# Two-layer graph network: the first layer's one-hots in batches of four groups instead of eight

## Chip, core and metric

One Trainium2 chip, one of its cores. The metric is the device time of one launch in microseconds (us). The kernel before took 1563.71 us, the median of three runs (1562.94 to 1566.05).

## What is computed

There are 6250 nodes with 128 features and 106250 edges `src -> dst`, sorted by `dst`. Cut to what matters:

```
# layer 0
att  = sigmoid(x[src] @ W_att[:d] + x[dst] @ W_att[d:] + b_att)
agg  = segment_sum((x[src] @ W_msg + b_msg) * att, dst)
h    = GRU(agg, x)                       # three gates of x @ W_hh.T and agg @ W_ih.T
x    = layernorm(x + batchnorm(h))
# layer 1
new  = x @ W_node.T + segment_sum(edge_attr, dst) @ W_in.T + segment_sum(edge_attr, src) @ W_out.T + glob + bias
x    = layernorm(x + new)
```

## The kernel before

The engines run their own instruction lists and meet at semaphores. Five strands matter.

**Panels (layer 0's sum over edges).** Targets are taken 5 at a time (`WT`); such a group has at most 128 edges, which lie one to a partition. Four groups are a unit (`UNIT`, 20 targets), seven units a panel (140 targets); there are 45 panels and 315 units. For each group two one-hot matrices are wanted: `lo_hot` (edges by the low 7 bits of the source, 128 columns) and `q_hot` (edges by high bits of the source and target in the group, 245 columns, padded to 246). TensorE multiplies them (`count`, L1345), four products for a unit, which gives how often each source meets each target. VectorE multiplies these counts into the unit's part of a panel of sigmoids (`weigh`, L975), which ScalarE has made (L561), and TensorE multiplies the finished panel by the table of messages (`sum_panel`, L1354).

The one-hots are made by VectorE in `find_hots(k)` (L963), for `BATCH` = 8 groups (two units) at a time: one comparison for `q_hot`, one for `lo_hot`. Both write bf16 and read two operands, both in SBUF: a row of numbers, and the edges' codes, each held twice side by side and broadcast. Batches alternate between two buffers. In VectorE's list a batch stands before `weigh(n)` of each even unit n, for the two units after the next, so there are 158 batches.

**Sums by target (layer 1).** Edge features come in 104 chunks of 1024 rows, by a transfer that SyncE issues (`load`, L398) into a ring of five slots `ea`. VectorE makes a one-hot (L981), TensorE sums (`sum_in`, L1268), VectorE adds (L991). Chunk c stands at unit 3.65 (c - 4) in both lists; the last 13 are placed among the steps of the GRU.

**Scattering by source (layer 1).** GpSimd writes each chunk's rows to HBM, sorted by source, with 8 indirect transfers of 128 rows (L530), 832 in all. They read their row numbers from `scatter_all`, which VectorE makes for four chunks at a time (L787 to L854). SyncE loads chunk c when the slot's 8 scatters (of chunk c - 5) have landed and the sum of chunk c - 5 is made:

```
            def load_next(c):
                s = c % EA
                sp.wait_ge(scattered[s], 16 * TPC * (c // EA))
                sp.wait_ge(in_summed, c - EA + 1)
                load(c)
```

**GRU.** When the panels are done, the 25 steps of the GRU run on all three compute engines. Then VectorE counts what did not fit anywhere (L1065 to L1078), every engine takes or skips a branch on that number, and VectorE signals `general_done` (L1138).

**Gathering back (the rest of layer 1).** SyncE waits for `general_done` and for all 832 scatters, then loads the sorted rows by windows (L459, L463). VectorE makes one-hots (L1147), TensorE sums (L1438), and layer norms and stores follow.

Of the kernel before, what the change touches and what calls it, by code (L numbers as in the profile page):

```python
# [6 lines left out]
ALU = mybir.AluOpType  # L7
# [7 lines left out]
P = 128  # L15
# [21 lines left out]
UNIT = 4  # L37
# [4 lines left out]
BATCH = 2 * UNIT  # L42
# [17 lines left out]
def gnn_two_layers(nc, x, xT, src, dst, edge_attr, W_msg, b_msg, W_att, b_att, W_ihT, b_ih, W_hhT, b_hh,  # L60
# [32 lines left out]
    with ExitStack() as ctx:  # L93
# [615 lines left out]
        def _(dve):  # L709
            v = nc.vector  # L710
# [42 lines left out]
            for h in range(2):  # L753
                last = v.tensor_copy(src_t[:, :, 4 * h:4 * h + 4].rearrange("p c j -> p j c"), turned[0][:, h])
# [19 lines left out]
            for h in range(2):  # L774
                last = v.tensor_copy(rel[:, 0:NC, 4 * h:4 * h + 4].rearrange("p c j -> p j c"), turned[1][:, h])
# [180 lines left out]
            def find_hots(k):  # L956
                first = k * BATCH
                dve.wait_ge(group_kept, first // P + 1)
                if k >= 2:
                    dve.wait_ge(c_ps, 2 * (k - 1))  # L960
                for o, no, of_edges in ((q_hot[k % 2], q_no, q_all), (lo_hot[k % 2], lo_no, lo_all)):
                    pairs = no.shape[1] // 2
                    last = v.tensor_tensor(o.rearrange("p w (q t) -> p w q t", t=2),  # L963
                                           no.rearrange("p (q t) -> p q t", t=2).unsqueeze(1).to_broadcast([P, BATCH, pairs, 2]),
                                           of_edges[:, first:first + BATCH].unsqueeze(2).to_broadcast([P, BATCH, pairs, 2]), ALU.is_equal)
                last.then_inc(hots_made, 1)


# [29 lines left out]
            for c in range(SUMS_BEFORE):  # L998
                find_in(c)
                if c >= 1:  # L1000
                    add_in(c - 1)
            keep_group(0)
            find_hots(0)
            find_group(1)
            for c in sums_at.get(0, []):
                find_in(c)
                add_in(c - 1)
            for n in range(NUNITS):
                if n == 1:
                    keep_group(1)  # L1010
                if n - 2 in groups_at:
                    keep_group(groups_at[n - 2])
                if n % 2 == 0 and n // 2 + 1 < -(-NUNITS // 2):
                    find_hots(n // 2 + 1)
                weigh(n)
                for c in sums_at.get(n + 1, []):
                    find_in(c)
                    add_in(c - 1)
                if n in groups_at:
                    find_group(groups_at[n])  # L1020
                for at, part_of_quad in ((n, find_hits), (n - 1, count_hits), (n - 3, find_ranks), (n - 4, sum_ranks), (n - 5, find_rows)):
                    if at in quads_at:
                        part_of_quad(quads_at[at])
# [59 lines left out]
            with dve.If(dve.value_load(n_left_i[0:1, 0:1], min_val=0, max_val=4 * E) > 0):  # L1083
# [16 lines left out]
                with dve.Fori(0, NC) as c:  # L1100
# [8 lines left out]
                    with dve.Fori(0, NB) as b:  # L1109
# [9 lines left out]
                        for acc, bank in ((acc_x, g_x_ps), (acc_in, g_in_ps), (acc_out, g_out_ps)):  # L1119
                            last = v.tensor_tensor(acc[:, bass.ds(b * P, P)], acc[:, bass.ds(b * P, P)], bank, ALU.add)  # L1120
# [386 lines left out]
```

## Time and profile before

| | before |
|---|---|
| median of 3 runs | 1563.71 us |
| the profiled execution, own time | 1561.96 us |
| its span, first to last instruction | 1560.1 us |
| busy TensorE / VectorE / ScalarE / GpSimd | 1314.4 / 1230.1 / 771.8 / 973.1 us |
| panels, about | 88 to 1062 us |
| GRU, about | 1092 to 1200 us |
| scatters (GpSimd), about | 38 to 1247 us |
| gathering back, from | 1248 us |

The chain that ended last is followed back from the last instruction. In the rows `by_src<-ea_all,scatter_all` is a scatter of 128 rows, `hots_all<-tab_all` a one-hot comparison of this change, `panels<-panels,ps` a `weigh`. The forms give partitions x elements of one partition, 128x1968 for 8 x 246 and 128x1024 for 8 x 128.

### The profile page before, as it was taken

Reading aid. Unit: us, or ns where it says so; the run is one execution under the profiler, and the core shown is the slowest. Engines: PE = TensorE matmul, PEld = TensorE weight load, DVE = VectorE, ACT = ScalarE, POOL = GpSimd, SP = SyncE. Lnnn points to the kernel's source line nnn. Section 1 sums busy time; section 2 is a strip of 40 time slices with the busy share of each in tenths; the row PEclk is TensorE's granted clock in tenths of the full one; section 3 lists DMA queues with packets and bytes.
Section 4 is the critical chain, followed back from the end, with each engine's and each line's share of the span. In section 5 each row is a group of like instructions: output and inputs, shape, how many; then the busy total and the mean of one; then the engine's idle time right before and its main releaser. Section 6 shows DMA issues by size and latency. Waiting matters only on the chain.

```text
span 1560.1 us, 28581 instructions
## 1 busy us (share of the span) xinstructions
PE 1314.4 (84%) x10341; PEld 1236.7 (79%) x10341; DVE 1230.1 (79%) x2140; ACT 771.8 (49%) x2467; POOL 973.1 (62%) x964
## 2 busy tenths in 40 slices
PE   2679899989989998988989998896887267889986
PEld 2668889988888898887988888886776267889986
DVE  9679999999989999978998899891566144677765
ACT  0077677767767777766766677660222000112112
POOL 2778788888788888887887888777777700000000
PEclk9859999999999999999999999998898589999999
DMA  5397555555556543333333333336432166667764
GB/s 175 91 230 177 148 136 137 152 135 141 141 144 159 136 129 102 93 96 98 103 96 105 100 94 108 96 107 233 132 107 91 56 227 214 220 223 230 242 214 134
DMA packets 224418, 224.29 MB, mean 144 GB/s; under 512 B 21372, under 2 KB 196866, under 8 KB 223762
## 3 DMA queue, kind: packets, MB, share of 16 engines
q1 hardware_dynamic: 182644, 151.52, 34.0%
q0 software_dynamic: 27264, 57.60, 11.9%
q10 hardware_dynamic: 14366, 13.30, 3.6%
q8 instruction: 84, 1.38, 0.4%
q14 instruction: 60, 0.49, 0.1%
HBM read 133.25 MB, written 89.09 MB: 143 GB/s over the span
## 4 chain that ended last, share of the span: by engine, by line
POOL 57%; issue 17%; PE 12%; DMA 6%; DVE 5%; SPq 1%; ACT 0%; POOLq 0%; DVEq 0%
POOL by_src L530 54%; PE ps L1438 9%; DMA ea_all<-by_src 6%; DVE hot L1147 2%; POOL ea_all L506 2%; PE ps L1312 1%; SPq L418 1%; PE ps L1298 1%; PE ps L1461 1%; PE ps L1459 1%; PE ps L1460 1%; SPq L420 1%; POOL fetched_src L499 0%; POOL fetched_dst L497 0%; DVE col L725 0%
## 5 line engine op out<-in xcount | busy, mean ns | idle before, releaser
L530 POOL DMA_INDIRECT by_src<-ea_all,scatter_all x832 | 912.9, 1097 | 259.6 <-issue 239.1
L561 ACT ACTIVATE panels<-b_ring,table_all 128x140 f32<-128x140 f32 x2205 | 680.2, 397 | 278.6 <-PE ps L1354 278.6
L1354 PE MATMUL ps<-panels,table_all 128*128 128x140 f32 x4410 | 586.3, 288 | 22.0 <-ACT agg_ring L571 22.0
L1354 PEld LDWEIGHTS ps<-panels,table_all 128*128 128x128 f32 x4410 | 554.9, 194 | 28.5 <-issue 26.7
L975 DVE TENSOR_TENSOR panels<-panels,ps 128x980 f32<-128x980 f32 x315 | 363.9, 1166 | 63.9 <-PE ps L1345 35.2
L963 DVE TENSOR_TENSOR hots_all<-tab_all 128x1968 bf16<-128x1968 bf16 (+1 forms) x316 | 280.8, 928 | 0.0
L1268 PE MATMUL ps<-hot,ea_all 128*128 128x72 f32 x1664 | 226.0, 295 | 43.2 <-DVE acc_in L991 24.2
L1268 PEld LDWEIGHTS ps<-hot,ea_all 128*128 128x128 f32 x1664 | 216.5, 211 | 57.8 <-issue 33.7
L1345 PE MATMUL ps<-hots_all 128*128 128x245 bf16 x1260 | 188.1, 274 | 45.9 <-DVE panels L975 45.6
L1438 PE MATMUL ps<-hot,ea_all 128*128 128x128 f32 x1176 | 145.6, 282 | 62.0 <-DVE hot L1147 56.1
L1438 PEld LDWEIGHTS ps<-hot,ea_all 128*128 128x128 f32 x1176 | 138.5, 196 | 68.6 <-DVE hot L1147 30.0
L1147 DVE TENSOR_TENSOR hot<-ps,ea_all 128x1536 f32<-128x1536 f32 x49 | 86.1, 1757 | 123.9 <-DMA ea_all<-by_src 98.3
L1345 PEld LDWEIGHTS ps<-hots_all 128*128 128x128 bf16 x1260 | 119.8, 100 | 70.2 <-issue 56.9
L659 ACT ACTIVATE table_all<-ps 128x128 f32<-128x128 f32 x49 | 13.6, 277 | 245.1 <-PE ps L1438 245.1
L1438 PE MATMUL ps<-ranks_all,ea_all 128*128 128x128 f32 x686 | 84.6, 276 | 0.0
L1438 PEld LDWEIGHTS ps<-ranks_all,ea_all 128*128 128x128 f32 x686 | 80.6, 192 | 0.0
L981 DVE TENSOR_TENSOR hot<-ps,rel 128x576 f32<-128x576 f32 x104 | 77.5, 746 | 0.0
L1029 DVE SCALAR_TENSOR_TENSOR tab_all<-ps,b_hh_sb,tab_all 128x250 f32<-128x250 f32 x25 | 11.9, 476 | 59.4 <-ACT tab_all L626 58.2
L824 DVE TENSOR_TENSOR ranks_all<-onehot,ps 128x1568 f32<-128x1568 bf16 x26 | 46.3, 1781 | 8.7 <-PE ps L1286 8.7
L626 ACT ACTIVATE tab_all<-ps,b_gate 128x250 f32<-128x250 f32 x25 | 11.7, 469 | 83.3 <-PE ps L1388 58.7
L1147 DVE TENSOR_TENSOR ranks_all<-ps,ea_all 128x896 f32<-128x896 f32 x49 | 52.4, 1070 | 0.0
L991 DVE TENSOR_TENSOR acc_in<-acc_in,ps 128x72 f32 x104 | 22.6, 217 | 30.5 <-PE ps L1268 30.5
(208 smaller groups left out, 947.4 us busy)
## 6 DMA issues: line engine op xcount, KB each, us to landing
ea_all<-in_edge_attr SPq DMA_DIRECT2D x104, 512.0 KB, 4.7
ea_all<-by_src SPq DMA_DIRECT2D x49, 792.0 KB, 4.4
ea_all<-by_src SPq DMA_DIRECT2D x49, 462.0 KB, 4.5
by_src<-zero SPq DMA_DIRECT2D x42, 528.0 KB
by_src<-ea_all,scatter_all POOLq DMA_INDIRECT x832
messages<-table_all SPq DMA_DIRECT2D x1, 3168.0 KB
b_ring<-b_dram ACTq DMA_DIRECT2D x45, 70.0 KB, 3.4
agg_dram<-agg_ring ACTq DMA_DIRECT2D x44, 70.0 KB
```

The lines of the kernel that those rows point to most:

```text
L506: nc.gpsimd.tensor_copy(ea[:, s, :, P], low[:, c]).then_inc(key_made, 1)
L530: pool.indirect_dma_start(by_src if c >= LATE_CHUNK else by_src[0:REST], bass.IndirectOffsetOnAxis(ap=scatter_all[:, c, j:j + 1], axis=0), ...
L561: last = nc.scalar.activation(panel[u % 2][:, h], b_ring[:, u % B_RING], ACT.Sigmoid, bias=table[:, h, P:P + 1])
L824: v.tensor_tensor(ranks.rearrange("p (k j) b -> p k j b", j=TPC), by_chunks, rank_bank.unsqueeze(2).to_broadcast([P, SLOTS, TPC, NB]), ALU ...
L963: last = v.tensor_tensor(o.rearrange("p w (q t) -> p w q t", t=2), no.rearrange("p (q t) -> p q t", t=2).unsqueeze(1).to_broadcast([P, BAT ...
L975: v.tensor_tensor(o, o, c_bank[n % 2].rearrange("p w (h d) -> p w h d", d=WT), ALU.mult).then_inc(weighted, 1)
L981: v.tensor_tensor(in_hot[:, c % 2], numbers[:, 0:SPAN].unsqueeze(1).to_broadcast([P, TPC, SPAN]), rel[:, c].unsqueeze(2).to_broadcast([P, ...
L1147: v.tensor_tensor(back_hot[half], every(numbers, n), tiles(rows[:, :, P], n), ALU.is_equal).then_inc(back_hot_made, 1)
L1268: last = mm(bank, values[:, j, 0:P], weights[:, j, :], start=(j == 0), stop=(j == n - 1))
L1345: last = mm(c_bank[n % 2][:, w], lo_hot[k % 2][:, at], q_hot[k % 2][:, at, 0:HQ], start=True, stop=True)
L1354: last = mm(agg_bank, table[:, h, 0:P], panel[uu % 2][:, h], start=(h == 0), stop=(h == NB - 1))
L1438: last = mm(out_bank[b % 2], back_rows[:, b % 2, FULL_TILES * half + j, 0:P], back_hot[half][:, j], start=first, stop=end)
```

## The change

Each of the two comparisons in `find_hots` is made as two: groups 0 to 3 of the batch, then groups 4 to 7. What is computed, the buffers, the waits in front and the one signal behind the last comparison stay.

```diff
                 for o, no, of_edges in ((q_hot[k % 2], q_no, q_all), (lo_hot[k % 2], lo_no, lo_all)):
                     pairs = no.shape[1] // 2
-                    last = v.tensor_tensor(o.rearrange("p w (q t) -> p w q t", t=2),
-                                           no.rearrange("p (q t) -> p q t", t=2).unsqueeze(1).to_broadcast([P, BATCH, pairs, 2]),
-                                           of_edges[:, first:first + BATCH].unsqueeze(2).to_broadcast([P, BATCH, pairs, 2]), ALU.is_equal)
+
+                    for w in range(0, BATCH, UNIT):
+                        last = v.tensor_tensor(o[:, w:w + UNIT].rearrange("p w (q t) -> p w q t", t=2),
+                                               no.rearrange("p (q t) -> p q t", t=2).unsqueeze(1).to_broadcast([P, UNIT, pairs, 2]),
+                                               of_edges[:, first + w:first + w + UNIT].unsqueeze(2).to_broadcast([P, UNIT, pairs, 2]),
+                                               ALU.is_equal)
                 last.then_inc(hots_made, 1)
```

VectorE's list early in the panels, before, from the end of a quad's one-hot over the next two `weigh` (L975), with a batch of one-hots (L963) between the quad's operations:

```order
L789 TENSOR_TENSOR alike<-bucket 128x256
L793 TENSOR_TENSOR onehot<-col_b,twice 128x1600
L963 TENSOR_TENSOR hots_all<-tab_all 128x1968
L963 TENSOR_TENSOR hots_all<-tab_all 128x1024
L975 TENSOR_TENSOR panels<-panels,ps 128x4x49x5
L800 TENSOR_TENSOR halves<-onehot 128x800
```

The same place of the changed kernel, where the one-hots' line is L965 and that of `weigh` L978:

```order
L789 TENSOR_TENSOR alike<-bucket 128x256
L793 TENSOR_TENSOR onehot<-col_b,twice 128x1600
L965 TENSOR_TENSOR hots_all<-tab_all 128x984 x2
L965 TENSOR_TENSOR hots_all<-tab_all 128x512 x2
L978 TENSOR_TENSOR panels<-panels,ps 128x4x49x5
L800 TENSOR_TENSOR halves<-onehot 128x800
```

Nothing has changed places: two rows have become four, directly behind one another.

A little later, before, the batch that stands in front of a `weigh` and of the ranks of a quad:

```order
L991 TENSOR_TENSOR acc_in<-acc_in,ps 128x72
L963 TENSOR_TENSOR hots_all<-tab_all 128x1968
L963 TENSOR_TENSOR hots_all<-tab_all 128x1024
L975 TENSOR_TENSOR panels<-panels,ps 128x4x49x5
L824 TENSOR_TENSOR ranks_all<-onehot,ps 128x1568
```

And the same rows of the changed kernel:

```order
L994 TENSOR_TENSOR acc_in<-acc_in,ps 128x72
L965 TENSOR_TENSOR hots_all<-tab_all 128x984 x2
L965 TENSOR_TENSOR hots_all<-tab_all 128x512 x2
L978 TENSOR_TENSOR panels<-panels,ps 128x4x49x5
L824 TENSOR_TENSOR ranks_all<-onehot,ps 128x1568
```

Here too only the two comparisons differ. The lists of the other engines hold the same operations in the same order.

## Rows read from the trace of the kernel before

**Rows 1.** The page: the span, and the chain that ended last by line

```profile
span 1560.1 us, 28581 instructions
...
POOL by_src L530 54%; PE ps L1438 9%; DMA ea_all<-by_src 6%; DVE hot L1147 2%; POOL ea_all L506 2%; PE ps L1312 1%; SPq L418 1%; PE ps L1298 1%; PE ps L1461 1%; PE ps L1459 1%; PE ps L1460 1%; SPq L420 1%; POOL fetched_src L499 0%; POOL fetched_dst L497 0%; DVE col L725 0%
```

**Rows 2.** Timeline from 1222 us: start us, us, engine, line, operation, [idle before]

```profile
1222.40 0.09 DVE L1138 MEMSET place<- 128x32 f32 x1 [1.38 <-issue]
...
1225.52 0.80 PE L1465 MATMUL ps<-w_glob_sb,vecs 128*128 128x128 f32 x2 [4.86 <-issue]
...
1245.78 0.96 POOL L530 DMA_INDIRECT by_src<-ea_all,scatter_all  x1 [0.30 <-issue]
1248.22 0.36 SPq L459 DMA_DIRECT2D ea_all<-by_src  x1
```

**Rows 3.** Line L530 (scatters): duration ns min/median/max, first and last start

```profile
L530 POOL DMA_INDIRECT by_src<-ea_all,scatter_all x832: 963/968/2675, 37.6 to 1245.8; - x167
```

**Rows 4.** Scatters' busy time (x count) in the panels, and near their end

```profile
88.00:578.00 490.00, 371.00 (x326) 0.96 0.60 150
578.00:1062.00 484.00, 368.87 (x332) 0.97 0.33 99
...
1210.00:1246.00 36.00, 27.27 (x29) 0.50 0.17 55
```

**Rows 5.** Timeline, two batches of one-hots and the scatters beside them

```profile
606.36 1.77 DVE L963 TENSOR_TENSOR hots_all<-tab_all 128x1968 bf16<-128x1968 bf16 x2
607.16 1.21 POOL L530 DMA_INDIRECT by_src<-ea_all,scatter_all  x1 [0.31 <-issue]
...
608.05 1.17 DVE L975 TENSOR_TENSOR panels<-panels,ps 128x980 f32<-128x980 f32 x1
...
619.68 1.76 DVE L963 TENSOR_TENSOR hots_all<-tab_all 128x1968 bf16<-128x1968 bf16 x2
...
620.09 2.22 POOL L530 DMA_INDIRECT by_src<-ea_all,scatter_all  x1 [0.30 <-issue]
```

**Rows 6.** Timeline, first and last scatter of the three kinds

```profile
89.09 1.34 POOL L530 DMA_INDIRECT by_src<-ea_all,scatter_all  x1 [0.30 <-issue]
...
1053.73 1.82 POOL L530 DMA_INDIRECT by_src<-ea_all,scatter_all  x1 [0.30 <-issue]
...
107.62 1.71 POOL L530 DMA_INDIRECT by_src<-ea_all,scatter_all  x1 [0.30 <-issue]
...
1034.05 1.68 POOL L530 DMA_INDIRECT by_src<-ea_all,scatter_all  x1 [0.30 <-issue]
...
101.82 1.38 POOL L530 DMA_INDIRECT by_src<-ea_all,scatter_all  x1 [0.30 <-issue]
...
1020.41 1.41 POOL L530 DMA_INDIRECT by_src<-ea_all,scatter_all  x1 [0.30 <-issue]
```

**Rows 7.** Groups by line and shape: busy us, mean ns of one, idle before

```profile
L975 DVE TENSOR_TENSOR panels<-panels,ps 128x980 f32<-128x980 f32 x315 | 363.9, 1166 | 63.9 <-PE ps L1345 35.2 <-ACT panels L561 28.1
L963 DVE TENSOR_TENSOR hots_all<-tab_all 128x1968 bf16<-128x1968 bf16 x158 | 185.5, 1174 | 0.0
L963 DVE TENSOR_TENSOR hots_all<-tab_all 128x1024 bf16<-128x1024 bf16 x158 | 107.6, 681 | 0.0
```

**Rows 8.** Busy PE, PEld, DVE, ACT, POOL in the halves of the panels

```profile
88.00:578.00 490.00, 448.05 (x3697) 419.55 (x3698) 461.69 (x714) 357.11 (x1169) 393.57 (x376) 0.96 0.60 150
578.00:1062.00 484.00, 437.01 (x3574) 411.16 (x3574) 431.21 (x672) 322.07 (x1053) 387.83 (x378) 0.97 0.33 99
```

**Rows 9.** One-hots of line L963 alone: busy VectorE (x count) in those halves

```profile
88.00:578.00 490.00, 145.71 (x164) 0.96 0.60 150
578.00:1062.00 484.00, 135.04 (x152) 0.97 0.33 99
```

**Rows 10.** Waits: TensorE in 578 to 1062 us, SyncE's queue in the whole span

```profile
PE ps L1268 <- DMA ea_all<-in_edge_attr: 15.2, 13, 3.0
...
SPq L398 <- DMA by_src<-ea_all,scatter_all: 965.9, 94, 14.7
```

**Rows 11.** Timeline, TensorE's last sum before the last panel

```profile
1065.91 3.69 PE L1268 MATMUL ps<-hot,ea_all 128*128 128x72 f32 x16 [3.57 <-DMA ea_all<-in_edge_attr]
```

## Prediction

> **What bounds the kernel now.** I read the chain that ended last first: scatters on GpSimd hold 54% of a span of 1560.1 us [rows 1]. Next, the place where that chain leaves GpSimd: its last scatter starts at 1245.78 us, and SyncE issues the first load back at 1248.22, while VectorE had signalled `general_done` by 1222.49 [rows 2]. So until 1248 us GpSimd sets the time, and the strand panels, GRU, `general_done` is about 25 us early. Behind 1248 us nothing is changed.
>
> GpSimd waits for nobody, but its scatters are not all alike: the median takes 968 ns, the longest 2675 [rows 3]. In the panels 326 + 332 = 658 of them took 371.0 + 368.9 = 739.9 us, 1.124 us each; late, when VectorE is nearly idle, 29 took 27.27 us, 0.94 each (the window cuts one), in line with the median [rows 4]. Against 0.968 that is 739.9 - 637 = 103 us too much, on the path that ends last.
>
> Where it comes from is seen beside the one-hots. A batch starts at 606.36; the scatter of 607.16 takes 1.21 us, 0.24 too long, so it seems to have begun its work at 607.40, which is 1.04 after the batch's start, when the first comparison has read its operands. The scatter of 620.09 takes 2.22, 1.25 too long: its work began 1.66 us after the batch's start at 619.68, when both comparisons had read theirs [rows 5]. I went through all 158 batches. 84 scatters started in the first comparison and were released at 1.05 (first 89.09, last 1053.73), 43.1 us over the median together; 26 started there too and were held through both (107.62 to 1034.05), 29.1 us; 34 started in the second and were held to 1.65 (101.82 to 1020.41), 12.7 us [rows 6]. Together 85 of the 103 us. The means fit chance: 43.1 / 84 = 0.51 is half of 1.05. `weigh`, with one operand in PSUM, holds nobody.
>
> So a comparison shuts a scatter out for its whole length, 1.05 and 0.55 us. The Trainium skill, "SBUF — State Buffer", section "Who interferes with whom", has such a lock: a VectorE instruction with two SBUF inputs blocks a GpSimd instruction that reads SBUF. The trace agrees, by the 2.22 us beside the usual 0.97.
>
> **What the change costs VectorE.** A batch of two takes 608.05 - 606.36 = 1.69 us from start to next start [rows 5]. The durations give a rate: (1174 - 681) ns / (1968 - 1024) = 0.522 ns an element [rows 7]. The batch's 2992 elements are 1.56 us of that, which leaves 0.13, or 0.065 us for each instruction. The halves keep the layout, so I keep the rate: 2 more instructions are 0.13 us a batch, times 158 is 20.5 us of VectorE. Bounds: 0 if the gap were hidden (nothing shows that), and at most the whole fixed part of a duration, 1174 - 1968 x 0.522 = 147 ns, so 2 x 158 x 0.147 = 46 us. I take 20.5, since starts, not durations, follow one another.
>
> How much of it reaches `general_done`? In the first half VectorE is busy 461.7 of 490 us, so it is nearly the bound [rows 8]; 82 batches lie there [rows 9], 10.7 us, of which I let three quarters through: +8. In the second it is busy 431.2 of 484 [rows 8]: 76 batches, 9.9 us, three quarters +7.5. But there the panels also hang on GpSimd: SyncE's loads wait for scatters, 94 times, and TensorE waits 15.2 us for loads in this half [rows 10], and 3.6 more before the last panel [rows 11]. With later panels or earlier scatters these waits go. I give back half of the first and all of the second: -7.5 and -3.5. Sum +4.5, between -8 and +21. `general_done` comes at 1222.5 + 4.5 = 1227.
>
> **What it gives GpSimd.** The elements are the same, but a hold is 984 x 0.522 + 0.03 = 0.54 us instead of 1.05, and 0.29 instead of 0.55. As many scatters start in holds (the holds' total length stays), about 110 in the long ones and 34 in the short. If released at the next end they wait 110 x 0.27 + 34 x 0.145 = 35 us. Some are held through: 26 of 110 missed a gap between two comparisons. With that quarter at each of three gaps, 55 scatters in the first half of `q` cost 13 x 0.61, 55 in the second 13 x 0.36, 17 in the first of `lo` 4 x 0.36, some twice: 15 us, and 50 in all. If instead the same quarter of batches never lets go, its 26 wait 1.2 us each, 32 us; the 84 others 23; the short ones 6; 61 in all. So 85 becomes 50 to 61: GpSimd gains 24 to 35 us. I take 28: last scatter at 1218, rows landed by 1220.
>
> **The sum.** The later of 1220 (GpSimd) and 1227 (`general_done`) decides. Now SyncE's own branch is no longer hidden: VectorE took 1.38 us past it, and TensorE's first product came 3.0 us after `general_done` [rows 2]. I take 1.5: first load back at 1228.7 instead of 1248.2. That is 19.5 us less. From the profiled run's own 1561.96 this is 1542.5; it lies 1.75 below the median of the runs, so in their terms 1563.7 - 19.5 = 1544.2. In general the gain is the smaller of GpSimd's 24 to 35 and of 24 less the slip of `general_done`.
>
> **Rivals.**
> Faster by 4 to 30 us, as above: 0.75. Within it, panels that recover all load waits (slip -6) give 30 us; GpSimd's low bound and a slip of +10 give 14.
>
> VectorE pays in full and the panels recover nothing: `general_done` + 20.5 + 1.5 = 1244.5, 3.7 us gained, and with 3 us for SyncE's branch 2.2: 1561.5, no change. For it speaks that VectorE is 94% busy in the first half; against it the load waits. 0.10.
>
> GpSimd gains nothing, because its wait is not the lock or the gaps are too short to enter: time as before, 1563.7. The same page of the Trainium skill says that `tensor_tensor` was not seen to stall a DMA issued by GpSimd, since making descriptors needs the write side (it calls this inferred); by it the change would only cost. The trace differs, by the 85 us. 0.04.
>
> Slower: the gaps do not release and a batch becomes one hold of 1.69 + 0.13 - 0.04 = 1.78 us. Then the 110 wait 1.2 us on average, 132, the short ones 10: GpSimd 57 us later, 1621. It decides from where held-through scatters rise from 26 to about 80. For it speaks that after some operations the gap was missed nearly always; against it 84 of 110. 0.05.
>
> Slower: an instruction costs its whole fixed part, 46 us on VectorE. With 35 of it on the path `general_done` is at 1258 and the load at 1259.5: +11, 1575. It decides when more than 24 us of slip reach `general_done`. The Trainium skill, "VectorE: DVE Perf Modes", section on the TRN2 errata, warns that many small tiles pay the fixed cost each. By its 58 cycles, 60 ns, that is an estimated 19 us, not 46. 0.06.
>
> **Numbers.** The three runs spread over 3 us, 0.2%, which is what can be told from no change. Faster by over 0.2% (3.1 us): 0.75 and a little of the second rival, 0.77. Within: 0.11. Slower: 0.12. The range leaves out the slower rivals and reaches from a slip of -6 to no change: 1534 to 1564.
>
> **What would show it.** The profile after should have 316 comparisons of 984 and 316 of 512 elements, near 660 and 415 ns; VectorE about 20 us busier; scatters in the panels near 1.08 us each instead of 1.124; the last scatter near 1218 and `general_done` near 1227, with SyncE's first load behind `general_done`. TensorE's waits for loads should shrink. I am wrong if comparisons of 984 elements lose the rate (over 0.6 ns an element), if scatters over 2.2 us become many, or if panels end 20 us later.

## Result and the profile after

The changed kernel took 1552.11 us, the median of 17 runs, against 1564.74 for 17 runs of the kernel before: 12.6 us less, where 19.5 were forecast. The ratio is 0.9904, with a 95% interval of 0.988 to 0.9928, or 11 to 19 us less; like all ratios here it leaves out executions more than 1.5% above the fastest of their kernel (three of the changed kernel's 17). The profiled execution took 1554.92 us by itself, 7 less than that of before.

The page of the changed kernel: the span, and the chain that ended last by line.

```profile
span 1553.1 us, 28897 instructions
...
POOL by_src L530 55%; PE ps L1441 9%; DMA ea_all<-by_src 6%; POOL ea_all L506 2%; DVE hot L1150 2%; POOL fetched_src L499 1%; PE ps L1464 1%; PE ps L1462 1%; PE ps L1463 1%; POOL fetched_dst L497 1%; DMA prev_i<-in_dst 0%; ACT hots_all L683 0%; DVE hots_all L865 0%; DVE panels L884 0%; DMA by_src<-ea_all,scatter_all 0%
```

The scatters still lead the chain, as in [rows 1]. The timeline of the changed kernel at the place of [rows 2]:

```profile
1219.65 0.09 DVE L1141 MEMSET place<- 128x32 f32 x1 [4.62 <-issue]
...
1236.98 0.97 POOL L530 DMA_INDIRECT by_src<-ea_all,scatter_all  x1 [0.30 <-issue]
1239.43 0.36 SPq L459 DMA_DIRECT2D ea_all<-by_src  x1
```

The first load back comes at 1239.4 instead of 1248.2, and what sets it is still the last scatter, 17 us behind `general_done`. The forecast had them the other way round. Groups by shape of the changed kernel:

```profile
L978 DVE TENSOR_TENSOR panels<-panels,ps 128x980 f32<-128x980 f32 x315 | 363.5, 1165 | 52.4 <-PE ps L1348 28.1 <-ACT panels L561 24.0
L965 DVE TENSOR_TENSOR hots_all<-tab_all 128x984 bf16<-128x984 bf16 x316 | 196.2, 660 | 0.0
L965 DVE TENSOR_TENSOR hots_all<-tab_all 128x512 bf16<-128x512 bf16 x316 | 118.3, 413 | 0.0
```

Against [rows 7] the rate is kept to the nanosecond (660 and 413; 660 and 415 were forecast). VectorE is 1251.4 - 1230.1 = 21.3 us busier over the whole execution (20.5 forecast). A new batch and the scatters beside it, in the changed kernel's timeline:

```profile
604.31 1.91 DVE L965 TENSOR_TENSOR hots_all<-tab_all 128x984 bf16<-128x984 bf16 x4
605.15 1.24 POOL L530 DMA_INDIRECT by_src<-ea_all,scatter_all  x1 [0.30 <-issue]
606.14 1.16 DVE L978 TENSOR_TENSOR panels<-panels,ps 128x980 f32<-128x980 f32 x1
```

The batch takes 1.83 us from start to next start (1.69 before), and the scatter that starts 0.84 us into it waits 0.27, to 1.11, the end of the second comparison. Now GpSimd's groups (busy us, mean ns, idle before). Of the kernel before:

```profile
L530 POOL DMA_INDIRECT by_src<-ea_all,scatter_all x832 | 912.9, 1097 | 259.6 <-issue 239.1 <-DVE scatter_all L854 19.8 <-POOL ea_all L506 0.3
L506 POOL CAST ea_all<-low 128x8 f32<-128x8 bf16 x104 | 32.8, 317 | 8.6 <-DVE low L764 8.4
L499 POOL DMA_INDIRECT fetched_src<-in_src,rp_idx x10 | 10.7, 1074 | 3.0 <-issue 3.0
L497 POOL DMA_INDIRECT fetched_dst<-in_dst,rp_idx x10 | 9.9, 992 | 1.7 <-issue 1.7
```

And of the changed kernel:

```profile
L530 POOL DMA_INDIRECT by_src<-ea_all,scatter_all x832 | 895.7, 1077 | 259.7 <-issue 239.6 <-DVE scatter_all L854 19.8 <-POOL ea_all L506 0.3
L506 POOL CAST ea_all<-low 128x8 f32<-128x8 bf16 x104 | 39.0, 377 | 9.0 <-DVE low L764 8.7
L499 POOL DMA_INDIRECT fetched_src<-in_src,rp_idx x10 | 12.0, 1196 | 3.0 <-issue 3.0
L497 POOL DMA_INDIRECT fetched_dst<-in_dst,rp_idx x10 | 10.5, 1045 | 1.7 <-issue 1.7
```

This is the whole difference between these two executions. Scatters gain 17.2 us; the casts, which read SBUF too, lose 6.2; the two gathers lose 1.9; 17.2 - 8.1 is 9, and the last scatter starts 8.8 us earlier. GpSimd's idle time is the same in both.

In what follows, **excess** is what scatters take over 968 ns when they start inside a one-hot comparison of L963 or its successor, summed over all batches, and **through** is how many of them were not released at the end of the comparison in which they started, but later. Both are counted as in the prediction: a scatter's start plus its excess is held against the ends of the comparisons, which are start + elements x 0.522 ns + 0.03 us. Before: 85.0 us, 26 through. Changed: 68.0 us, 38 through. The prediction's count leaves out scatters that start in the first 40 ns of a batch. There is one such in the trace of before, at 194.32 us, held through for 1.6 us, so with it before has 86.6 us and 27. In gap, after_gap and lo_psum they weigh more and are counted in below; in the other kernels either way of counting differs by at most 2 us and 3 scatters, and in quarters, where ends lie close together, by up to 10 scatters.

### The profile page after: what moved, and what is told of

The parts are those of the page before. It is cut to its first block, busy times and chain, and to the rows that moved or that the text cites. A ratio compares the mean times of both kernels' runs of the same rounds, so it can differ in the third digit from the quotient of the medians.

```text
span 1553.1 us, 28897 instructions
## 1 busy us (share of the span) xinstructions
PE 1315.3 (85%) x10341; PEld 1236.5 (80%) x10341; DVE 1251.4 (81%) x2456; ACT 772.7 (50%) x2467; POOL 963.9 (62%) x964
## 4 chain that ended last, share of the span: by engine, by line
POOL 59%; issue 18%; PE 11%; DMA 6%; DVE 4%; ACT 0%; POOLq 0%; ACTq 0%; SPq 0%; DVEq 0%
POOL by_src L530 55%; PE ps L1441 9%; DMA ea_all<-by_src 6%; POOL ea_all L506 2%; DVE hot L1150 2%; POOL fetched_src L499 1%; PE ps L1464 1%; PE ps L1462 1%; PE ps L1463 1%; POOL fetched_dst L497 1%; DMA prev_i<-in_dst 0%; ACT hots_all L683 0%; DVE hots_all L865 0%; DVE panels L884 0%; DMA by_src<-ea_all,scatter_all 0%
## 5 line engine op out<-in xcount | busy, mean ns | idle before, releaser
L530 POOL DMA_INDIRECT by_src<-ea_all,scatter_all x832 | 895.7, 1077 | 259.7 <-issue 239.6
L1357 PE MATMUL ps<-panels,table_all 128*128 128x140 f32 x4410 | 588.0, 288 | 20.5 <-ACT agg_ring L571 20.4
L978 DVE TENSOR_TENSOR panels<-panels,ps 128x980 f32<-128x980 f32 x315 | 363.5, 1165 | 52.4 <-PE ps L1348 28.1
L965 DVE TENSOR_TENSOR hots_all<-tab_all 128x984 bf16<-128x984 bf16 (+1 forms) x632 | 302.3, 536 | 0.0
L1271 PE MATMUL ps<-hot,ea_all 128*128 128x72 f32 x1664 | 222.0, 291 | 25.9 <-DVE acc_in L994 25.5
L1150 DVE TENSOR_TENSOR ranks_all<-ps,ea_all 128x896 f32<-128x896 f32 x49 | 52.4, 1070 | 0.0
L830 DVE TENSOR_REDUCE place<-ranks_all 128x32 f32<-128x1568 f32 x26 | 46.0, 1769 | 0.0
```

The source lines that it names most:

```text
L530: pool.indirect_dma_start(by_src if c >= LATE_CHUNK else by_src[0:REST], bass.IndirectOffsetOnAxis(ap=scatter_all[:, c, j:j + 1], axis=0), ...
L830: v.tensor_reduce(place[:], ranks, AX.X, ALU.add).then_inc(*place_done())
L965: last = v.tensor_tensor(o[:, w:w + UNIT].rearrange("p w (q t) -> p w q t", t=2), no.rearrange("p (q t) -> p q t", t=2).unsqueeze(1).to_br ...
L978: v.tensor_tensor(o, o, c_bank[n % 2].rearrange("p w (h d) -> p w h d", d=WT), ALU.mult).then_inc(weighted, 1)
L1150: v.tensor_tensor(back_hot[half], every(numbers, n), tiles(rows[:, :, P], n), ALU.is_equal).then_inc(back_hot_made, 1)
L1271: last = mm(bank, values[:, j, 0:P], weights[:, j, :], start=(j == 0), stop=(j == n - 1))
```

## Experiments

Each variant is timed against the kernel before on the same chip; lo_psum and after_again were executed once only. Every kernel has one profiled execution (the changed one two), so excess, through and the times of single events are those of one execution, and ratios those of 4 to 17. Theory A: a comparison with two SBUF inputs shuts GpSimd out while it runs, and GpSimd sets the end, so what counts is how long scatters are shut out. Rivals: the added instructions only shift phases (B), or VectorE's time decides (C).

**plus_two.** More instructions, same comparisons.

```diff
                 last.then_inc(hots_made, 1)
+                v.memset(tiny[:, (z := next(tinies)):z + 1], 0.0)
+                v.memset(tiny[:, (z := next(tinies)):z + 1], 0.0)
```

> The kernel before, with two tiny memsets of VectorE (one bf16 column each, no input) behind each batch of one-hots: 316 more instructions, comparisons left whole. Theory A (shorter holds let scatters in earlier): nothing is gained, since the comparisons still shut scatters out for 1.05 and 0.55 us. Scatters in the panels stay near 1.12 us each, the last one near 1247 us, and the time within 0.3% of before, though VectorE is some 20 us busier. Theory B (more VectorE instructions merely shift the phases of the engines): the time falls by about 12 us, as with the change. Theory C (GpSimd doesn't bind): the time rises by 10 to 20 us.

Ratio 0.9997 (0.9971 to 1.0022). Excess 87.5 us, 28 through, first load back at 1248.15. A number of instructions by itself gains nothing. VectorE was only 3.6 us busier (1233.7): such a memset moves the next instruction by 0.01 us, not 0.065, so this run doesn't test C.

**plus_copies** does, with instructions of full fixed cost.

```diff
                 last.then_inc(hots_made, 1)
+                for _ in range(2):
+                    v.tensor_copy(tiny[:, (z := next(tinies)):z + 1], numbers[:, 0:1])
```

> The kernel before with two VectorE copies of one PSUM column behind each batch of one-hots: 316 instructions with the fixed cost of an instruction (0.06 to 0.07 us each, 20 us in all, as the change adds), and no SBUF input, so nothing new shuts GpSimd out. Theory A (the 20 us of VectorE are covered, since GpSimd ends last and the panels partly wait for it): time within 0.3% of before, last scatter near 1247 us, general_done 0 to 15 us later than 1222.5. Rival (the 20 us reach the end): 8 to 20 us above before.

Ratio 1.0033 (1.001 to 1.0056), about 5 us slower, between the two. Its timeline (the end of the general part is L1142 here):

```profile
1228.97 0.09 DVE L1142 MEMSET place<- 128x32 f32 x1 [4.14 <-issue]
...
1254.42 0.97 POOL L532 DMA_INDIRECT by_src<-ea_all,scatter_all  x1 [0.30 <-issue]
1256.85 0.36 SPq L461 DMA_DIRECT2D ea_all<-by_src  x1
```

`general_done` slipped 6.6 us for 20 us of VectorE (busy 1250.4), and doesn't decide. GpSimd ended 8.6 us later in this execution, mainly since the excess was 94.1 instead of 85.0 with equal comparisons. So C is wrong as to the path, and a part of B seems right: when a scatter meets a comparison is worth several us too.

**lo_psum.** The second comparison gets one input from PSUM.

```diff
-                for o, no, of_edges in ((q_hot[k % 2], q_no, q_all), (lo_hot[k % 2], lo_no, lo_all)):
+                for o, no, of_edges in ((q_hot[k % 2], q_no, q_all), (lo_hot[k % 2], numbers, lo_all)):
```

> The kernel before, but lo_hot compares numbers that lie in PSUM as f32 (the same values) instead of bf16 in SBUF, so this comparison has one SBUF input. Theory A (two SBUF inputs shut GpSimd out): no scatter that starts in the second comparison is held, and none is held beyond the first; excess in batches 50 to 60 us (the first comparison alone). Rival (any comparison that writes bf16 shuts GpSimd out): scatters are held through a second comparison that is now 1.1 us long, excess over 100 us. In both VectorE is some 80 us busier (1024 elements at 1.04 ns in place of 0.52), so the time is 30 to 70 us above before.

One execution: 1567.64 us, 4 above the median of before (1563.56), where 30 to 70 were expected. Excess 56.9 us, of which 56.7 from 118 scatters that started in the first comparison, every one released at its end; 26 started in the second, and none of them waited over 0.02 us. Its timeline:

```profile
607.29 1.17 DVE L963 TENSOR_TENSOR hots_all<-tab_all 128x1968 bf16<-128x1968 bf16 x1
607.74 1.57 POOL L530 DMA_INDIRECT by_src<-ea_all,scatter_all  x1 [0.31 <-issue]
608.39 1.21 DVE L963 TENSOR_TENSOR hots_all<-ps,tab_all 128x1024 bf16<-128x1024 f32 x1
```

The scatter that started 0.45 us into the first waited 0.60, to 1.05; the second, though 1.21 us long, keeps nobody. That bears out Theory A, but this comparison also reads f32 and runs at half the rate (1214 ns for 1024 elements), so by itself this run can't tell the second SBUF input from the fast rate. The GRU's instructions can. In the kernel before, an addition (L1031) with one input in PSUM and another (L1041) with both in SBUF have the same shape, type and length:

```profile
1139.96 0.41 DVE L1031 TENSOR_TENSOR tab_all<-tab_all,ps 128x250 f32<-128x250 f32 x1
1140.02 0.96 POOL L530 DMA_INDIRECT by_src<-ea_all,scatter_all  x1 [0.30 <-issue]
...
1141.20 0.42 DVE L1041 TENSOR_TENSOR panels<-tab_all 128x250 f32<-128x250 f32 x1
1141.29 1.17 POOL L530 DMA_INDIRECT by_src<-ea_all,scatter_all  x1 [0.31 <-issue]
```

The first scatter takes its 0.96 us, the second waits 0.20. Over the 13 traces, 200 of 223 scatters that started in L1036, L1039 or L1041 (f32, both inputs in SBUF) waited for more than 0.06 us, and 0 of 69 that started in L1031. So the lock needs neither bf16 nor the fast rate; it goes with two inputs in SBUF.

In lo_psum GpSimd was done at 1233; `general_done` came at 1253.5, so VectorE's 84 us more (191.8 against 107.6) did decide, and cost more than GpSimd had gained.

**split_q.** The change for `q_hot` alone (`step` is 4 groups for it, 8 for `lo_hot`).

```diff
-                    for w in range(0, BATCH, UNIT):
+                    step = UNIT if no is q_no else BATCH
+                    for w in range(0, BATCH, step):
```

> The change in q_hot alone: two comparisons of 984 elements, lo_hot whole (1024), 3 instructions a batch. Theory A: the long comparison costs scatters 72 of the 85 us, so most of the change's gain is here: excess in batches 70 to 75 us, against 68 with the change in full and 85 before; the time 7 to 12 us below before. Theory B: half of the added instructions, half of the gain, about 6 us.

Ratio 0.9853 (0.9818 to 0.9889), 19 us below before in the medians, more than the 7 to 12 expected. The intervals of this and of the whole change (0.988 to 0.9928) just overlap, so that it is the better of the two is likely and not certain. Excess 62.5, 30 through, casts 32.3 us. So splitting `lo_hot` shows no gain. That a fourth instruction is one more end at which a scatter can be passed over would explain it (38 through with the change, 30 here), but no run tests this by itself.

**quarters.** Eight comparisons a batch.

```diff
-                    for w in range(0, BATCH, UNIT):
+                    for w in range(0, BATCH, 2):
```

> Each batch of one-hots in eight comparisons of two groups (492 and 256 elements), directly behind one another: 6 more instructions than before, 62 us of VectorE by 0.065 each. Released scatters wait 0.14 us; a batch that never lets go now holds for 2.1 us. Theory A: excess in batches 45 to 60 us, but VectorE becomes the bound: panels end some 25 to 40 us later than with the change, general_done near 1250 to 1260, time 5 to 20 us above before. Rival (VectorE's added time is covered whatever it is): 20 us below before.

Ratio 1.0332 (1.0279 to 1.0384), 50 us above. Slower, as Theory A said, but not for its reason. VectorE was 65 us dearer (busy 1294.9), yet GpSimd ended last again:

```profile
1294.91 0.97 POOL L530 DMA_INDIRECT by_src<-ea_all,scatter_all  x1 [0.30 <-issue]
1297.41 0.36 SPq L459 DMA_DIRECT2D ea_all<-by_src  x1
```

Excess 116.0 us, and 78 through, which cost 106 of it. With more and shorter comparisons back to back more scatters are passed over, and one that is passed over once stays out to the batch's end, all 78 of them.

**gap** and **after_gap.** A memset without input between two comparisons, in the kernel before and in the changed one.

```diff
+                    if no is q_no:
+                        v.memset(tiny[:, (z := next(tinies)):z + 1], 0.0)
```

In after_gap the condition is `if no is q_no or w == 0`, so that a memset stands between each two of the four.

> The kernel before with one tiny memset of VectorE (one bf16 column, no input, about 0.1 us) between the two comparisons of each batch. Theory A1 (scatters are held through because the next comparison stands directly behind): the 26 to 28 scatters held through both (29 to 31 us) are released at the first end; excess in batches 70 us against 85, time 8 to 15 us below before. Theory A2 (being held through hangs on what runs in front of the batch, L826 and L830 above all, not on the gap): still 25 or so held through, excess 85, time as before.

> The changed kernel with a tiny memset of VectorE between each two of a batch's four comparisons, 3 a batch, some 30 us more of VectorE. Theory A1: nothing is held through; excess in batches near 35 us against 68, last scatter 15 to 25 us earlier than with the change; general_done, some 10 us later than the change's 1219.7, then binds with it; time 8 to 14 us below the change. Theory A2: as the change, or up to 5 us slower.

gap: 0.9988 (0.9958 to 1.0019), no difference in time, where A1 said 8 to 15 us; excess 86.0, 21 through (before, counted the same way, 86.6 and 27). after_gap: 0.983 (0.9788 to 0.9872), an interval clear of the changed kernel's; excess 60.6, 22 through, where A1 said 35 and none. What is told apart is which batches hold through. In both kernels all 21 and all 22 stood directly behind L826 or L830 (two operations on a quad's ranks); behind anything else not one was left, where the kernel before had 11 and the changed one 16. So A1 holds for the others and A2 for those two. In gap that gained nothing: more scatters happened to start in the first comparison and wait (124 against 113) and behind L826 and L830 (21 held through against 16). In lo_psum, where no second lock follows, the 18 behind L826 and L830 were released. Why these two operations matter I can't say. The memset is nearly free. Group of after_gap:

```profile
L972 DVE MEMSET tiny<- 128x1 bf16 x474 | 28.0, 59 | 0.0
```

It moves what is behind it by about 10 ns: from the start of a comparison to the next start it is 590 and 593 ns behind `q_hot` and 347 behind the first of `lo_hot`, where the changed kernel has 583, 582 and 336.

**apart.** The two whole comparisons on both sides of `weigh`.

```diff
-                    find_hots(n // 2 + 1)
+                    find_hots(n // 2 + 1, 0)
                 weigh(n)
+                if n % 2 == 0 and n // 2 + 1 < -(-NUNITS // 2):
+                    find_hots(n // 2 + 1, 1)
```

> The kernel before with its two whole comparisons on both sides of weigh(n), in place of directly behind one another: no instruction more, the holds as long as before. Theory A: the 26 scatters that were held through both comparisons (29 us) are released at the first end, some 0.6 us earlier each, so the excess falls from 85 to about 69 us and the time by 10 to 15 us, as much as with the change. Rival: what holds scatters through is not that the comparisons follow directly; then the excess stays at 85 us and the time as before or up to 5 us above, since TensorE gets its one-hots later.

Ratio 1.0172 (1.0135 to 1.021), 30 us above before in the medians: Theory A's number was wrong in sign. None is held through into the other comparison, as expected; three are held on into other operations that stand directly behind the second one (at 581.42 us L800 to L804, which have two SBUF inputs too). But the excess is 123.8 us, from 252 scatters instead of 144. The timeline shows why:

```profile
608.74 1.18 DVE L963 TENSOR_TENSOR hots_all<-tab_all 128x1968 bf16<-128x1968 bf16 x1
609.35 1.41 POOL L530 DMA_INDIRECT by_src<-ea_all,scatter_all  x1 [0.30 <-issue]
609.83 1.17 DVE L976 TENSOR_TENSOR panels<-panels,ps 128x980 f32<-128x980 f32 x1
610.92 0.69 DVE L963 TENSOR_TENSOR hots_all<-tab_all 128x1024 bf16<-128x1024 bf16 x1
611.06 1.38 POOL L530 DMA_INDIRECT by_src<-ea_all,scatter_all  x1 [0.30 <-issue]
```

A scatter that nothing holds up takes 0.97 us, and the next starts 0.30 later, so they start every 1.27 us. A batch in one piece can catch one, seldom two. With a `weigh` of 1.09 us between them (609.83 to 610.92), the one that the first comparison releases, at 609.79, is followed 1.27 us later, at 611.06, by one that starts inside the second and waits again. The chance arithmetic of the prediction (starts spread evenly) is blind to that.

**spread.** The change's four comparisons, but each unit's two in front of its own `weigh`.

```diff
-                if n % 2 == 0 and n // 2 + 1 < -(-NUNITS // 2):
-                    find_hots(n // 2 + 1)
+                if n + 2 < NUNITS + NUNITS % 2:
+                    find_half(n + 2)
```

`find_half` signals behind each unit's two, and TensorE's `count` waits for the unit instead of the batch.

> The same four comparisons a batch as after the change, but 984 + 512 elements in front of weigh(n) and 984 + 512 in front of weigh(n + 1). Theory A: no scatter is held for more than 0.9 us; excess in batches near 45 us against 68 with the change and 85 before. GpSimd ends near 1205 us, so general_done (near 1220) takes over and the time is 20 to 25 us below before, 8 to 12 below the change. Rival: scatters held through are rare and cost little in both; then it is as the change, 12 us below before.

Ratio 0.9786 (0.9744 to 0.9827), 31 us below. Excess 53.0, 37 through. A scatter passed over here loses only a short comparison. `general_done` came at 1204.5 and the first load back at 1217.1: GpSimd still decides, against the expectation. Its busy time is 938.9 us, 25 less than the changed kernel's 963.9, which covers the 22 us by which the first load came earlier.

**spread_gap.** The same with the memset between the unit's two comparisons.

```diff
                 for o, no, of_edges in ((q_hot[k % 2], q_no, q_all), (lo_hot[k % 2], lo_no, lo_all)):
...
+                    if no is q_no:
+                        v.memset(tiny[:, (z := next(tinies)):z + 1], 0.0)
```

> The kernel in which each unit's 984 and 512 elements stand in front of its own weigh, with a tiny memset between the two comparisons. The 37 scatters held through both (25 us) fall to those behind L826 and L830, about 10; excess in comparisons 53 us there, 35 to 40 here; last scatter 10 to 15 us earlier, near 1202, so general_done (near 1205 to 1208) becomes the later one. Time 0 to 10 us below the version without the memset, 1525 to 1533 us.

Ratio 0.9758 (0.9731 to 0.9785), 1527.09 us, the fastest here, 37 us below before; its interval overlaps spread's. Excess 42.1, 14 through. Now the order at the end has turned:

```profile
1196.67 0.97 POOL L532 DMA_INDIRECT by_src<-ea_all,scatter_all  x1 [0.30 <-issue]
...
1212.47 0.09 DVE L1144 MEMSET place<- 128x32 f32 x1 [4.31 <-issue]
1212.58 0.36 SPq L461 DMA_DIRECT2D ea_all<-by_src  x1
```

GpSimd is done 15 us before `general_done`, and SyncE loads 0.11 us behind it. From here on only the strand that ends in `general_done` can gain.

**after_again.** The changed kernel profiled once more, for what is chance.

> The changed kernel once more, unchanged, for a second profile. If the 68 us of excess and the 8 us more in GpSimd's casts and gathers of the first profile are chance of phase, this execution shows other numbers at a time near 1552 us: excess in the comparisons 55 to 70 us, casts nearer 33 us, scatters held through again about a third of those that start in a comparison. If they belong to the change, they come again.

1560.11 us, excess 65.0, 37 through of those that started in a comparison, first load back at 1245.2. Its casts:

```profile
L506 POOL CAST ea_all<-low 128x8 f32<-128x8 bf16 x104 | 38.9, 376 | 8.8 <-DVE low L764 8.6
```

The casts' 6 us came again, against my guess of 33 us; in every other variant but quarters (36.7) they take 31 to 34. So they seem to belong to this arrangement; why was not tested. The excess and the number held through came again too. The execution was 5 us longer than the first one, and its first load back came only 3 us earlier than before's. What differed are the waits outside the one-hots: scatters that started in the quads' comparisons and additions (L789 to L804 and L808, all with two SBUF inputs) waited 23.0 us here, 14.5 in the first profile and 12.7 before. That shows how much two profiles of one kernel differ (17 runs went from 1534 to 1566).

| | ratio to before | excess, us | through | `general_done` | first load back |
|---|---|---|---|---|---|
| before | 1 | 85.0 | 26 | 1222.5 | 1248.2 |
| changed | 0.9904 | 68.0 | 38 | 1219.7 | 1239.4 |
| after_again | one execution | 65.0 | 37 | 1217.1 | 1245.2 |
| split_q | 0.9853 | 62.5 | 30 | 1211.9 | 1229.2 |
| after_gap | 0.983 | 60.6 | 22 | 1220.8 | 1220.8 |
| spread | 0.9786 | 53.0 | 37 | 1204.5 | 1217.1 |
| spread_gap | 0.9758 | 42.1 | 14 | 1212.6 | 1212.6 |
| gap | 0.9988 | 86.0 | 21 | 1212.6 | 1241.9 |
| plus_two | 0.9997 | 87.5 | 28 | 1221.6 | 1248.2 |
| lo_psum | one execution | 56.9 | 0 | 1253.5 | 1253.5 |
| plus_copies | 1.0033 | 94.1 | 26 | 1229.1 | 1256.9 |
| apart | 1.0172 | 123.8 | 3 | 1257.8 | 1285.8 |
| quarters | 1.0332 | 116.0 | 78 | 1281.9 | 1297.4 |

The ratios follow the last column, to the several us by which one execution differs from the median (gap's profile shows 6 us less, its ratio none). In all rows but three (after_gap, spread_gap, lo_psum) that column is the last scatter and 2.4 to 2.5 us; in those three it is `general_done`.

## Why the prediction was right, and where it was off

**What bounds the kernel: right.** GpSimd's scatters set the end before and after, and the comparisons of `find_hots` stretch them. lo_psum and the GRU's additions show that it is the second SBUF input; plus_two that it isn't the number of instructions. The Trainium skill, "SBUF — State Buffer", section "Who interferes with whom", says that `tensor_tensor` was not seen to stall a DMA issued by GpSimd, and gives a reason that it calls inferred. The traces of this case differ: a `tensor_tensor` with both inputs in SBUF delayed an indirect DMA of 0.97 us to up to 2.58 (at 194.32 us, before), and in lo_psum, with one input in PSUM, none of 26 waited over 0.02 us.

**VectorE's price: right in size.** 21.3 us for 20.5. From start to next start a batch takes 1.83 us instead of 1.69, 0.14 more for 0.13.

**The slip of `general_done`: +4.5 forecast, -2.8 measured.** The load waits did go; the groups of TensorE's sums in the page of the changed kernel show none (DVE's adder is all that is left):

```profile
L1271 PE MATMUL ps<-hot,ea_all 128*128 128x72 f32 x1664 | 222.0, 291 | 25.9 <-DVE acc_in L994 25.5
```

[Rows 10] had 15.2 us of them, and [rows 11] 3.6. I gave back half of the first and all of the second; the panels recovered more. VectorE's idle time in front of `weigh` fell from 63.9 us [rows 7] to 52.4. The count that precedes the branch was done 6 us earlier than before (1215.0 against 1221.0), and the branch then took 4.6 us instead of 1.4.

**GpSimd's gain: 28 forecast (24 to 35), 17.2 measured in the scatters, 9 in all. This is the step that was mis-sized, twice.** First, of the 24 to 35 us I put forward, the low end came from the assumption that the same quarter of the scatters is held through. It was 30%: of the 124 that started in the two `q_hot` comparisons and waited, 37 were passed over, and one that started in a `lo_hot` comparison; 38 at 1.16 us, 43.9 us where 32 were put down. The released ones cost 24, near the 23 + 6. With more ends behind one another more scatters are passed over, and for the rest of the batch; quarters shows where that leads. Second, I counted scatters alone. GpSimd's casts and gathers are shut out too, and they lost 8.1 us. They were in the profile, 33 + 21 us of GpSimd's time, with excesses of their own, and I left them out.

**The sum.** Since GpSimd gained 9 and not 28, it and not `general_done` decided, and SyncE's 1.5 us never came up. Had it, it would have been 0.1, as spread_gap and after_gap show. (The sum's 1228.7 should read 1228.5: 1222.5 + 4.5 + 1.5.) The forecast named the wrong strand as the last one, so that the time still lies well inside the range is in part luck: the gain that set it, GpSimd's, lies outside the bounds I gave for it, and the range was wide enough since it reached to no change. In the median of the runs the gain is 12.6 us, in the two profiled executions 7 and 2; the ledger above is the first one's, and none of a median execution was taken.

**The rivals.** "The gaps do not release" was the right worry at the wrong dose: of those that could be passed over, four in a row pass over 27%, eight in a row half, and turn the gain into a loss of 50 us. "VectorE pays in full" did not come: plus_copies let 6.6 of its 20 us through to `general_done`. That a batch is held through by what runs in front of it I had seen ("after some operations the gap was missed nearly always") and made nothing of.

## What to carry to other kernels

When GpSimd issues many indirect transfers and sets the end, look at the spread between the median and the mean of their durations: here 968 against 1097 ns was 107 us, and most of it was VectorE comparisons with both inputs in SBUF. Shorten the longest such operations, but part them by something that doesn't read two SBUF inputs, since several back to back can act as one. Other work did best (spread, 31 us); a memset of one column at 0.01 us helped in the changed kernel and not in the one before. And check that the pieces do not fall one GpSimd period apart, which made apart 30 us slower with the same operations. Then look again at who ends last: after 37 us of gain it is the strand that ends in `general_done`.

## What was not expected of the hardware

- Both inputs in SBUF are enough for a VectorE `tensor_tensor` to shut an indirect DMA of GpSimd out, in f32 (128x250, 0.42 us each: 200 of 223 scatters waited) as in bf16; beside the same shape with one input in PSUM none of 69 waited.
- A waiting GpSimd instruction is not always served between two VectorE instructions. Of those that started in a comparison with another one behind and waited, it was passed over in 26 of 110 cases in batches of two, 38 of 139 in batches of four, and 78 of 157 in batches of eight (73 of 135 when starts between two comparisons and waits under 0.02 us are not counted); and once passed over it waited each time for the last of the row.
- In a batch directly behind L826 or L830 it was passed over in 16 of 16 cases before, in 22 of 22 with the change, and in 43 of 43 in gap and after_gap, in spite of the memset; but in none of 18 when the next comparison had an input in PSUM.
- A VectorE memset of one column moved the next instruction by 7 to 11 ns (gap, after_gap), where a copy of one PSUM column moved it by 65 to 69 ns, as much as the fixed part of a comparison.
- The skipped branch between the count and `general_done` took VectorE 1.4 us in the kernel before and in lo_psum, and 3.7 to 4.6 us in the others. What decides that stayed open.
